# A mixture-of-experts stage: the second expert product from fp16 parts, with the splits of w2 placed in and ahead of the expert loop

## The chip, the cores and the metric

One core of one Trainium2 chip runs the whole program. The metric is the device time of one execution, in microseconds. The engines are TensorE (PE for its matmuls, PEld for its weight loads), VectorE (DVE), ScalarE (ACT), GpSimd (POOL) and SyncE (SP, which here issues every DMA). Each engine works through its own instructions in program order and waits on semaphores.

## What is computed

A block of three parts on 256 tokens (4 batches of 64, width 256), each added to the residual stream. The first is cross-attention with 16 heads over 1024 context vectors a batch. The second is a gated product with a bank of 2048 keys and values. The third, around which the change lies, is a mixture of 8 experts: each expert takes, of each batch, the 17 tokens with its highest router scores.

```python
def _L0_attn_ref(q, k, v):                     # the bank
    scores = jnp.einsum('btd,nd->btn', q, k)
    ...
    gated = jax.nn.gelu(scores / norm * sqrt_n, approximate=False)
    return jnp.einsum('btn,no->bto', gated, v)

def _L0_ffn_ref(x, router_w, w1, b1, w2, b2):  # the experts
    ...
    gate_vals, sel_idx = jax.lax.top_k(scores_t, capacity)
    tokens = x[b_idx, sel_idx]
    h = jnp.einsum('becd,edh->bech', tokens, w1) + b1[None, :, None, :]
    h = jax.nn.gelu(h, approximate=False)
    y = jnp.einsum('bech,ehd->becd', h, w2) + b2[None, :, None, :]
    gated = y * gate_vals[..., None]
    out = jnp.zeros_like(x).at[b_idx, sel_idx].add(gated)
```

w1 is 256 x 1024 and w2 is 1024 x 256 for each expert, 1 MB each in f32.

## The kernel before

The tokens are two tiles of 128. Many products are made from fp16 parts: an f32 operand a is kept as hi = fp16(a) and lo = fp16(a - hi), and a product is three fp16 matmuls, hi·hi, hi·lo and lo·hi (`PARTS`). ScalarE writes the hi part, VectorE or GpSimd the lo part.

The attention runs in 32 tiles until about 125 us of the span. The bank's stage follows, up to about 164 us, and does the two token tiles one after the other: scores (L647), squares and their sum (`bank_norm`, L924), GELU (`bank_gelu`, L929), transposes on TensorE (L655), their split (`bank_turned`, L938 on ScalarE, L1034 on VectorE) and the product with the values (`bank_values`, L662). Ahead of the second tile's scores stand the attention's output projection (L626), its norm, a transpose of the normalised tokens (`turn_x1`, L634), ScalarE's copy of that (`x1_turned`, L874) and VectorE's lo part (`x1_lo`); TensorE fills the time with `bank_values` of the first tile. Then come the router, the ranks and the gather, to about 173 us.

In the expert stage each expert has 68 slots (4 batches of 17 tokens, `AS`). Its first product (`expert_up`, L708) is 48 fp16 matmuls with w1 parts as weights and 68 columns moving. VectorE adds b1 (`add_b1`, L1250, two halves), ScalarE applies GELU (L1008, two halves) into `h_act`. The second product (`expert_down`, L735) is 8 f32 matmuls with the 68 columns of `h_act` as weights and 256 columns of w2 moving; the trace shows each as two instructions. VectorE scales the result by the slots' probabilities and adds the scaled b2 (L1272, `y_sb`); ScalarE scales b2 (L1013) and makes the hi part of the result (`result_hi`, L974), GpSimd its lo part (L493); `mix` (L746) scatters both into two banks of PSUM.

The loop over experts is written out per engine. In iteration e, TensorE does `expert_up(e+1)`, `turn_own(e+1)`, `expert_down(e)`, `mix(e-1)`. VectorE does `add_b1(e+1)`, `first_lo(e+2)` (two instructions of 128 x 1024, L1032) and the result of e. ScalarE does the GELU of e, the scaled b2, a copy for `mix` (L1017), `result_hi(e-1)` and `first_hi(e+3)` (two instructions, L968). So w1 of the first two experts is split in the bank's stage, with GpSimd making the lo parts (L450, L454), and the other six from just ahead of the loop on.

Weights arrive in four ring buffers: `region_0`, `region_k`, `region_c`, `region_q`. Each holds a w1 and a w2; `load_w1` is L301 and `load_w2` is L306. The third expert's pair goes to `region_c`, which is free only when the attention has ended.

## Time and profile before

| | |
|---|---|
| median of 3 runs | 223.14 us (222.76 to 224.01) |
| the profiled execution | 223.03 us, span 221.2 us |
| PE, PEld busy | 93%, 71% of the span |
| DVE, ACT, POOL busy | 56%, 65%, 55% |
| mean granted clock | 0.989 |

Busy shares are means over stages that differ: in the expert loop TensorE is busy nearly throughout and the other engines have gaps, while attention loads all five. The span is the time from the first to the last instruction; the execution's own time adds 1.8 us around it.

### The profile page before, as it was taken

How to read it: one execution, taken by the hardware profiler on the slowest of the kernel's cores; microseconds unless marked ns; L12 is line 12 of the kernel's file. 1: busy time of each engine (PE TensorE's matmuls, PEld its weight loads, DVE VectorE, ACT ScalarE, POOL GpSimd, SP SyncE). 2: the span in 40 equal slices, each digit the busy share in tenths (PEclk: the TensorE clock that was granted, in tenths of full speed). 3: DMA queues.
4: the chain of work that ended last, by engine and by line, in shares of the span. 5: the costliest groups of instructions: out<-in, count | busy, mean ns of one | idle time of the engine just before them, and what ended most of it. 6: DMA issues, size and time to landing. Idle time of an engine off the chain costs nothing.

```text
span 221.2 us, 5276 instructions
## 1 busy us (share of the span) xinstructions
PE 206.6 (93%) x2159; PEld 157.1 (71%) x2159; DVE 124.2 (56%) x232; ACT 143.4 (65%) x248; POOL 120.8 (55%) x96
## 2 busy tenths in 40 slices
PE   0799989999999999999999999999887899999994
PEld 0675546778777778787788779865866877777762
DVE  2257786667657485436696502521659666666502
ACT  2257789978988789766477776515656876665320
POOL 2026659999999999996816993340443011111110
PEclk9999999999999999999999999999997999999998
DMA  6999999899999798899539999964000049963001
GB/s 187 325 401 431 357 197 198 181 180 134 193 178 185 136 200 162 153 136 231 103 90 387 357 215 183 382 222 184 0 1 3 3 142 347 325 201 135 3 0 47
DMA packets 68209, 41.44 MB, mean 187 GB/s; under 512 B 54605, under 2 KB 64533, under 8 KB 67861
## 3 DMA queue, kind: packets, MB, share of 16 engines
q1 hardware_dynamic: 68184, 41.10, 74.2%
q8 instruction: 17, 0.28, 0.5%
q14 instruction: 8, 0.06, 0.1%
HBM read 27.21 MB, written 0.26 MB: 124 GB/s over the span
## 4 chain that ended last, share of the span: by engine, by line
PE 87%; DVE 3%; issue 3%; ACT 3%; POOL 2%; POOLq 0%; DVEq 0%; ACTq 0%
PE ps L597 19%; PE ps L561 18%; PE ps L735 13%; PE ps L708 6%; PE ps L503 5%; PE ps L647 5%; PE ps L522 4%; PE ps L662 3%; PE ps L528 2%; PE ps L615 2%; PE ps L626 2%; PE ps L582 2%; PE ps L655 1%; PE ps L746 1%; POOL region_a L454 1%
## 5 line engine op out<-in xcount | busy, mean ns | idle before, releaser
L1175 DVE TENSOR_REDUCE nmax<-ps 128x1 f32<-128x1024 f32 x32 | 39.2, 1224 | 26.0 <-PE ps L561 26.0
L597 PE MATMUL ps<-region_t,region_c 128*128 128x128 f16 x768 | 47.6, 219 | 0.0
L561 PE MATMUL ps<-region_x,region_q 128*128 128x512 f16 x192 | 46.5, 379 | 1.0 <-ACT region_p L898 1.0
L597 PEld LDWEIGHTS ps<-region_t,region_c 128*128 128x128 f16 x768 | 45.3, 98 | 3.0
L898 ACT ACTIVATE region_p<-ps,nbias 128x1024 f32<-128x1024 f32 x32 | 35.9, 1121 | 14.1 <-DVE nbias L1177 14.1
L420 POOL TENSOR_TENSOR region<-region_p,region 128x1024 f16<-128x1024 f32 x19 | 40.3, 2132 | 5.3 <-ACT region L883 4.8
L561 PEld LDWEIGHTS ps<-region_x,region_q 128*128 128x128 f16 x192 | 17.5, 98 | 18.0 <-issue 1.9
L1034 DVE TENSOR_TENSOR region_t<-ps,region_t 128x512 f16<-128x512 f32 x34 | 22.1, 686 | 7.7 <-ACT region_t L848 5.0
L493 POOL TENSOR_TENSOR region_t<-region_t 68x256 f16<-68x256 f32 x7 | 4.7, 671 | 39.1 <-ACT region_t L974 39.1
L883 ACT CAST region<-region_p 128x1024 f16<-128x1024 f32 x18 | 18.8, 1046 | 0.5
L848 ACT CAST region_t<-ps 128x512 f16<-128x512 f32 x26 | 13.9, 588 | 7.0 <-PE ps L503 7.0
L503 PEld LDWEIGHTS ps<-ident,region_p 128*128 128x128 f32 x104 | 12.0, 140 | 2.4
L503 PE MATMUL ps<-ident,region_p 128*128 128x128 f32 x104 | 13.6, 274 | 0.0
L390 POOL TENSOR_TENSOR region_c<-ctx_in,region_c 128x1024 f16<-128x1024 f32 x4 | 8.5, 2132 | 6.8 <-ACT region_c L851 6.7
L662 PE MATMUL ps<-region_v,region_t 128*128 128x256 f16 x96 | 11.6, 272 | 0.6 <-DVE region_t L1034 0.6
L427 POOL TENSOR_SCALAR region_k<-region_k 128x1024 f32<-128x1024 f32 x4 | 11.1, 2777 | 0.0
L1250 DVE SCALAR_TENSOR_TENSOR region_t<-ps,b1T 128x272 f32<-128x272 f32 x16 | 7.1, 442 | 6.8 <-PE ps L708 6.7
L662 PEld LDWEIGHTS ps<-region_v,region_t 128*128 128x128 f16 x96 | 9.3, 98 | 2.1 <-issue 0.6
L1272 DVE SCALAR_TENSOR_TENSOR region_t<-ps,slot_prob,region_p 68x256 f32<-68x256 f32 x8 | 3.8, 480 | 12.3 <-PE ps L735 12.3
L647 PE MATMUL ps<-region,wk_sb 128*128 128x512 f16 x48 | 10.7, 379 | 0.0
L522 PE MATMUL ps<-xT,region_a 128*128 128x256 f32 x32 | 9.3, 442 | 0.0
L1017 ACT CAST region<-ps 68x256 f16<-68x256 f32 x7 | 2.5, 363 | 10.1 <-PE ps L746 10.1
...
## 6 DMA issues: line engine op xcount, KB each, us to landing
...
```

Source lines behind the costliest of these rows:

```text
L420: pool.tensor_tensor(staged[:, slot(key), 1], src, staged[:, slot(key), 0], ALU.subtract).then_inc(part_lo, 1)
L503: mm = pe.transpose(dst, src, idn)
L522: mm = pe.matmul(dst[:, (mm_ % 2) * TOK:(mm_ % 2 + 1) * TOK], wq_sb[:, c, mm_ * P:(mm_ + 1) * P], xT[:, c, :], start=(c == 0), stop=(c == ...
L561: mm = pe.matmul(score_ps(g)[:, half * BANK:(half + 1) * BANK], qt[:, qw, b, 2 * t:2 * t + 2, :], ctxT[:, b % 2, cw, half * BANK:(half + 1 ...
L597: mm = pe.matmul(bank(1, PV)[:, q * P:(q + 1) * P], ctx_sb[:, b, cw, c], pT[:, g % TURNED, pw, c, :], start=(c == 0 and cw + pw == 0), sto ...
L647: mm = pe.matmul(bank(j, n), xT_split[:, xw, c, j * P:(j + 1) * P], kT[:, n, kw, c, :], start=(c == 0 and xw + kw == 0), stop=(c == DC - 1 ...
L662: mm = pe.matmul(bank(j, 0)[:, 0:D], actT[:, aw, j, i, :], v_split[:, vw, i * D:(i + 1) * D], start=(i == 0 and aw + vw == 0), stop=(i == ...
L735: mm = pe.matmul(result_ps(e), h_act[:, e % 2, m, :], w2_sb[e % RING][:, m, :], start=(m == 0), stop=(m == HC - 1))
L883: act.copy(staged[:, slot(key), 0], src).then_inc(part_hi, 1)
L898: act.activation(probs[:, g % 3, :], score_ps(g), ACT.Exp, bias=nbias[:, g:g + 1], accum_out=den[:, g:g + 1]).then_inc(exped, 1)
L1034: return dve.tensor_tensor(dst, src, hi, ALU.subtract)
L1175: dve.tensor_reduce(nmax[:, g:g + 1], score_ps(g), AX.X, ALU.max, negate=True).then_inc(nmax_ok, 1)
```

## The change

`expert_down` multiplies from fp16 parts: 24 fp16 matmuls take the place of 8 in f32. For that each w2 is split, hi on ScalarE (`second_hi`) and lo on VectorE (`second_lo`), in two instructions of 128 x 1024 each, and the output of GELU is split by GpSimd (`split_hidden`, four instructions an expert). The scaling of b2 goes from ScalarE to GpSimd. The w2 of experts 0 to 3 and the w1 of expert 2 are split in the bank's stage; w1 3 to 7 and w2 4 to 7 in the loop, in pieces. The split w2 reuse ring buffers and the context's buffer, and `load_w2` waits accordingly. w1 has four split buffers instead of three, the third of them where Wo was.

```diff
         w1_split = [halves(r).rearrange("p w (c h) -> p w c h", c=DC)
-                    for r in (region_x[:, :], region_a[:, 2048:4096], region_v[:, 0:2048])]
+                    for r in (region_x[:, :], region_a[:, 2048:4096], wo_sb[:, :, :].rearrange("p m d -> p (m d)"),
+                              region_v[:, 0:2048])]
...
+        ring_w2 = [r[:, 2048:4096] for r in rings]
+        ctx_flat = ctx_in32[:, :, :, :].rearrange("p b c d -> p (b c d)")
+        w2_raw = ring_w2 + [ring_w2[3], ctx_flat, ring_w2[3], ctx_flat]
+        w2_split = [halves(r) for r in (ctx_flat, ring_w2[0], ring_w2[1], ring_w2[2], region_v[:, 2048:4096],
+                                        ring_w2[0], ring_w2[1], ring_w2[2])]
...
+                if e == RING:
+                    sp.wait_ge(w2_lo, 2 * RING)
+                elif e == RING + 1:
+                    sp.wait_ge(y_ps, 1)
+                elif e > RING + 1:
+                    sp.wait_ge(w2_lo, 2 * (e - 1))
+                sp.dma_start(w2_raw[e].rearrange("p (m d) -> p m d", m=HC), w2[e].rearrange("(m p) d -> p m d", p=P)).then_inc(w2_in[e], 16)
...
+            def result_lo(e):
                 pool.wait_ge(y_hi, e + 1)
...
+            def scale_bias(e):
+                pool.tensor_scalar(b2_bc[:, e, :], b2_bc[:, e, :], slot_prob[:, e:e + 1], None, ALU.mult).then_inc(b2_scaled, 1)
+            def split_hidden(e):
+                if e >= 2:
+                    pool.wait_ge(y_ps, e - 1)
+                for half in range(2):
+                    ms = slice(4 * half, 4 * half + 4)
+                    pool.wait_ge(hid_ok, 2 * e + half + 1)
+                    link(pool.tensor_copy(h_split[:, 0, e % 2, ms, :], h_act[:, e % 2, ms, :]))
+                    pool.tensor_tensor(h_split[:, 1, e % 2, ms, :], h_act[:, e % 2, ms, :], h_split[:, 0, e % 2, ms, :],
+                                       ALU.subtract).then_inc(h_lo, 1)
+            pool.wait_ge(b2_in, 16)
+            pool.wait_ge(slot_ok, 1)
+            scale_bias(0)
+            split_hidden(0)
+            for e in range(E):
+                if e:
+                    result_lo(e - 1)
+                if e + 1 < E:
+                    split_hidden(e + 1)
+                    scale_bias(e + 1)
...
-                pe.wait_ge(w2_in[e % RING], 16 * (e // RING + 1))
-                pe.wait_ge(hid_ok, 2 * (e + 1))
+                pe.wait_ge(w2_lo, 2 * (e + 1))
+                pe.wait_ge(h_lo, 2 * (e + 1))
...
                 for m in range(HC):
-                    mm = pe.matmul(result_ps(e), h_act[:, e % 2, m, :], w2_sb[e % RING][:, m, :],
-                                   start=(m == 0), stop=(m == HC - 1))
+                    for hw, ww in PARTS:
+                        mm = pe.matmul(result_ps(e), h_split[:, hw, e % 2, m, :], w2_split[e][:, ww, m * D:(m + 1) * D],
+                                       start=(m == 0 and hw + ww == 0), stop=(m == HC - 1 and hw == 1))
...
+                if e >= RING:
+                    act.wait_ge(hid_ps, 2 * (e - RING + 1))
+                elif e == 3:
+                    act.wait_ge(bank_out, NJ)
                 elif e == 2:
-                    act.wait_ge(bank_out, NJ)
+                    act.wait_ge(wo_ps, NJ)
...
+            def second_hi(e, pieces=range(2)):
+                act.wait_ge(w2_in[e], 16)
+                if e == 0:
+                    act.wait_ge(ctx_lo, B)
+                elif e < RING:
+                    act.wait_ge(w2_lo, 2 * e)
+                elif e == RING:
+                    act.wait_ge(bank_out, NJ)
+                else:
+                    act.wait_ge(y_ps, e - RING + 1)
+                for n in pieces:
+                    cols = slice(1024 * n, 1024 * (n + 1))
+                    act.mul(w2_split[e][:, 0, cols], w2_raw[e][:, cols], WSCALE).then_inc(w2_hi, 1)
             first_hi(0)
+            second_hi(0)
...
             bank_norm(0, range(4))
             load_table(ACT.Gelu)
             recip_copy(GROUPS - 1)
+            second_hi(1, [0])
             for n in range(4):
                 bank_gelu(0, n)
             bank_turned(0, (0, 1))
             act.wait_ge(vp_ps, 1)
             act.copy(aT[:, 0:4, :], bank(1, 0)).then_inc(vp_out, 1)
+            second_hi(1, [1])
             bank_turned(0, (2, 3))
             first_hi(1)
+            first_hi(2)
+            second_hi(2, [0])
             x1_turned(1)
+            second_hi(2, [1])
             bank_norm(1, range(4))
+            second_hi(3, [0])
             bank_gelu(1, 0)
             bank_gelu(1, 1)
             bank_turned(1, (0,))
             bank_gelu(1, 2)
             bank_turned(1, (1,))
             bank_gelu(1, 3)
+            second_hi(3, [1])
...
                 if e:
                     result_hi(e - 1)
-                if e + 3 < E:
-                    first_hi(e + 3)
+                if e == 0:
+                    first_hi(3)
+                if e == 1:
+                    first_hi(4)
+                    second_hi(4, [0])
+                if e == 2:
+                    second_hi(4, [1])
+                    first_hi(5)
+                if e == 3:
+                    second_hi(5)
+                    first_hi(6, [0])
+                if e == 4:
+                    first_hi(6, [1])
+                    second_hi(6)
+                if e == 5:
+                    first_hi(7)
+                    second_hi(7, [0])
+                if e == 6:
+                    second_hi(7, [1])
...
+            def second_lo(e, pieces=range(2)):
+                for n in pieces:
+                    dve.wait_ge(w2_hi, 2 * e + n + 1)
+                    cols = slice(1024 * n, 1024 * (n + 1))
+                    lo_part(w2_split[e][:, 1, cols], w2_split[e][:, 0, cols], w2_raw[e][:, cols], WSCALE).then_inc(w2_lo, 1)
...
             scale_attended(GROUPS - 2) if (STEPS - 1 - 10) // GT < GROUPS - 2 else None
+            second_lo(0)
             mean_square(0)
+            second_lo(1, [0])
             scale_attended(GROUPS - 1)
             bank_turned(0, (0, 1))
...
+            second_lo(1, [1])
             residual1(1)
             normalise(x1, [1], variance(x1, [1]))
             x1_lo(1)
+            first_lo(2)
+            second_lo(2)
             mean_square(1)
...
             bank_turned(1, [1])
+            second_lo(3, [0])
             router_prob()
-            bank_turned(1, [2, 3])
+            bank_turned(1, [2])
+            second_lo(3, [1])
+            bank_turned(1, [3])
...
             for e in range(E):
                 if e + 1 < E:
                     add_b1(e + 1)
-                if e + 2 < E:
-                    first_lo(e + 2)
+                if e == 0:
+                    first_lo(3)
+                if e == 1:
+                    first_lo(4, [1])
+                    second_lo(4, [0])
+                if e == 2:
+                    first_lo(5)
+                if e == 3:
+                    second_lo(5, [1])
+                    first_lo(6, [0])
+                if e == 4:
+                    second_lo(6)
+                if e == 5:
+                    first_lo(7, [1])
+                    second_lo(7, [0])
                 dve.wait_ge(y_ps, e + 1)
                 dve.wait_ge(b2_scaled, e + 1)
                 if e >= 2:
                     dve.wait_ge(y_lo, e - 1)
-                dve.scalar_tensor_tensor(out=y_sb[:, e % 2, :], in0=result_ps(e), scalar=slot_prob[:, e:e + 1],
+                dve.scalar_tensor_tensor(out=y_sb[:, e % 2, :], in0=result_ps(e), scalar=slot_scaled[:, e:e + 1],
                                          in1=b2_bc[:, e, :], op0=ALU.mult, op1=ALU.add).then_inc(y_ok, 1)
+                if e == 0:
+                    first_lo(4, [0])
+                if e == 1:
+                    second_lo(4, [1])
+                if e == 2:
+                    second_lo(5, [0])
+                if e == 3:
+                    first_lo(6, [1])
+                if e == 4:
+                    first_lo(7, [0])
+                if e == 5:
+                    second_lo(7, [1])
```

ScalarE in the bank's stage, at the end of the first tile and the start of the second. Rows of before; `region_a<-region_k` is `first_hi(1)`, `wk_sb<-ps 128x2x128` is `x1_turned(1)`:

```order
L982 COPY region_w<-ps 128x512
L938 CAST region_t<-ps 128x512 x2
L968 ACTIVATE region_a<-region_k 128x1024 x2
L874 CAST wk_sb<-ps 128x2x128
L924 ACTIVATE region_t,ssq<-ps 128x512 x4
L929 ACTIVATE region_t<-ps,rnorm 128x512 x2
```

The same place now; `wo_sb<-region_c` is `first_hi(2)`, `region_k<-region_c` is `second_hi(2)`, `region_c<-region_q` is `second_hi(3)`:

```order
L1032 COPY region_w<-ps 128x512
L1016 ACTIVATE region<-region_k 128x1024
L971 CAST region_t<-ps 128x512 x2
L1003 ACTIVATE region_a<-region_k 128x1024 x2
L1003 ACTIVATE wo_sb<-region_c 128x1024 x2
L1016 ACTIVATE region_k<-region_c 128x1024
L907 CAST wk_sb<-ps 128x2x128
L1016 ACTIVATE region_k<-region_c 128x1024
L957 ACTIVATE region_t,ssq<-ps 128x512 x4
L1016 ACTIVATE region_c<-region_q 128x1024
```

`x1_turned(1)` now stands behind three more instructions that read `region_c`, the third ring buffer.

VectorE in the expert loop, one iteration and the next result. Before (L1250 is `add_b1`, L1032 `first_lo`, L1272 the result):

```order
L1272 SCALAR_TENSOR_TENSOR region_t<-ps,slot_prob,region_p 68x256
L1250 SCALAR_TENSOR_TENSOR region_t<-ps,b1T 128x272 x2
L1032 SCALAR_TENSOR_TENSOR region_a<-region,region_a 128x1024 x2
L1272 SCALAR_TENSOR_TENSOR region_t<-ps,slot_prob,region_p 68x256
L1250 SCALAR_TENSOR_TENSOR region_t<-ps,b1T 128x272 x2
L1032 SCALAR_TENSOR_TENSOR region_v<-region_k,region_v 128x1024 x2
```

Now (L1331 is `add_b1`, L1100 a lo part, L1366 the result; `region_a` and `wo_sb` take w1 parts, `region` a w2 part):

```order
L1366 SCALAR_TENSOR_TENSOR region_t<-ps,slot_scaled,region_p 68x256
L1100 SCALAR_TENSOR_TENSOR region_v<-region_q,region_v 128x1024
L1331 SCALAR_TENSOR_TENSOR region_t<-ps,b1T 128x272 x2
L1100 SCALAR_TENSOR_TENSOR region_a<-region_k,region_a 128x1024 x2
L1366 SCALAR_TENSOR_TENSOR region_t<-ps,slot_scaled,region_p 68x256
L1100 SCALAR_TENSOR_TENSOR region<-ctx_in,region 128x1024
L1331 SCALAR_TENSOR_TENSOR region_t<-ps,b1T 128x272 x2
```

Two lo parts stand ahead of each result as before, and a third one now stands between the result and the next `add_b1`.

ScalarE in the same iterations. Before (L1008 is GELU, L1017 the copy for `mix`, L974 `result_hi`, L968 `first_hi`):

```order
L1008 ACTIVATE region_t<-region_t 128x272 x2
L1013 ACTIVATE region_p<-region_p,slot_prob 68x256
L1017 CAST region<-ps 68x256
L974 CAST region_t<-region_t 68x256
L968 ACTIVATE region_v<-region_k 128x1024 x2
L1008 ACTIVATE region_t<-region_t 128x272 x2
```

Now (L1063 is GELU, L1068 the copy, L1023 `result_hi`, L1003 `first_hi`, L1016 `second_hi`):

```order
L1016 ACTIVATE region_v<-region_q 128x1024
L1003 ACTIVATE region_a<-region_k 128x1024 x2
L1063 ACTIVATE region_t<-region_t 128x272 x2
L1068 CAST region<-ps 68x256
L1023 CAST region_t<-region_t 68x256
L1016 ACTIVATE region<-ctx_in 128x1024 x2
L1003 ACTIVATE wo_sb<-region_c 128x1024
```

Every hi part of the loop from expert 4 on is queued behind a `result_hi`, three of them between one `result_hi` and the next GELU.

## Rows read from the trace of the kernel before

**Rows 1.** Page, part 4: shares of the chain of waits that ended last.

```profile
PE 87%; DVE 3%; issue 3%; ACT 3%; POOL 2%; POOLq 0%; DVEq 0%; ACTq 0%
```

**Rows 2.** Chain of waits within one expert: start us, us, engine, line, times.

```profile
185.41 0.44 PE ps L746 x4
185.85 1.48 PE ps L708 x48
187.33 0.11 PE ps L725 x2
187.44 3.46 PE ps L735 x16
```

**Rows 3.** Chain of waits: twelve fp16 matmuls with 256 columns moving.

```profile
146.10 1.31 PE ps L662 x12
```

**Rows 4.** Timeline of one expert: start us, us, engine, line, operation.

```profile
185.44 0.48 DVE L1272 SCALAR_TENSOR_TENSOR region_t<-ps,slot_prob,region_p 68x256 f32<-68x256 f32 x1 [0.86 <-PE ps L735]
...
186.21 0.40 ACT L974 CAST region_t<-region_t 68x256 f16<-68x256 f32 x1
...
186.51 2.00 ACT L968 ACTIVATE region_v<-region_k 128x1024 f16<-128x1024 f32 x2
...
186.69 0.67 POOL L493 TENSOR_TENSOR region_t<-region_t 68x256 f16<-68x256 f32 x1 [4.64 <-ACT region_t L974]
...
187.36 0.44 DVE L1250 SCALAR_TENSOR_TENSOR region_t<-ps,b1T 128x272 f32<-128x272 f32 x1 [0.30 <-PE ps L708]
...
187.72 2.35 DVE L1032 SCALAR_TENSOR_TENSOR region_a<-region,region_a 128x1024 f16<-128x1024 f32 x2
...
190.94 0.48 DVE L1272 SCALAR_TENSOR_TENSOR region_t<-ps,slot_prob,region_p 68x256 f32<-68x256 f32 x1 [0.86 <-PE ps L735]
```

**Rows 5.** Groups by line, GpSimd: busy us, mean ns of one, idle before.

```profile
L427 POOL TENSOR_SCALAR region_k<-region_k 128x1024 f32<-128x1024 f32 x4 | 11.1, 2777 | 0.0
...
L429 POOL CAST region_v<-region_k 128x1024 f16<-128x1024 f32 x4 | 4.2, 1041 | 0.0
...
L454 POOL TENSOR_TENSOR region_x<-region,region_x 128x1024 f16<-128x1024 f32 x2 | 4.2, 2129 | 0.0
...
L411 POOL CAST ident<-ident 128x128 f16<-128x128 f32 x1 | 0.3, 290 | 0.1
```

**Rows 6.** Timeline: the first GELU; first, sixth and last result row of VectorE.

```profile
174.99 0.89 ACT L1008 ACTIVATE region_t<-region_t 128x272 f32<-128x272 f32 x2
...
180.38 0.48 DVE L1272 SCALAR_TENSOR_TENSOR region_t<-ps,slot_prob,region_p 68x256 f32<-68x256 f32 x1 [1.38 <-PE ps L735]
...
207.44 0.48 DVE L1272 SCALAR_TENSOR_TENSOR region_t<-ps,slot_prob,region_p 68x256 f32<-68x256 f32 x1 [0.87 <-PE ps L735]
...
216.83 0.48 DVE L1272 SCALAR_TENSOR_TENSOR region_t<-ps,slot_prob,region_p 68x256 f32<-68x256 f32 x1 [3.41 <-PE ps L735]
```

**Rows 7.** Timeline of ScalarE in the bank's stage.

```profile
134.50 0.69 ACT L929 ACTIVATE region_t<-ps,rnorm 128x512 f32<-128x512 f32 x1 [1.69 <-POOL rnorm L458]
...
140.25 2.01 ACT L968 ACTIVATE region_a<-region_k 128x1024 f16<-128x1024 f32 x2
...
146.14 0.37 ACT L874 CAST wk_sb<-ps 128x256 f16<-128x256 f32 x1 [3.87 <-PE ps L634]
```

**Rows 8.** Timeline of GpSimd, 129 to 134 us.

```profile
129.66 4.22 POOL L454 TENSOR_TENSOR region_x<-region,region_x 128x1024 f16<-128x1024 f32 x2
```

**Rows 9.** DMA of the third w2: ns, start; us to landing.

```profile
L306 SPq DMA_DIRECT2D region_c<-in_L_ffn_w_dram x1: 1146/1146/1146, 136.3 to 136.3; - x1
...
DMA to landing us min/median/max: 11.7/11.7/11.7
```

**Rows 10.** Chain of waits: bank scores of the second token tile begin.

```profile
147.41 0.65 PE ps L647 x3
```

**Rows 11.** Windows: us, busy (x) by engine, then clock, DMA share, GB/s.

```profile
164.00:168.00 4.00, 1.90 (x12) 1.03 (x10) 3.41 (x13) 1.48 (x5) 1.71 (x4) 1.00 0.00 0
...
168.00:172.00 4.00, 4.00 (x93) 3.48 (x93) 3.62 (x12) 2.89 (x7) 0.67 (x1) 0.57 0.01 4
```

42 lines of the change are left out of this document (16 added, 26 removed).

## Prediction

> **What bounds the kernel now.** I read the shares of the chain of waits first. TensorE holds 87% of it [rows 1], so the chain says where TensorE's own work must shrink. The chain within one expert follows: mixing 0.44 us, first product 1.48, a small transpose 0.11, second product 3.46, and again [rows 2]. It has no wait in it, so the period is 0.44 + 1.48 + 0.11 + 3.46 = 5.49 us and TensorE sets it. The timeline of the same stretch shows what the other engines do meanwhile: VectorE's result rows start at 185.44 and 190.94, 5.50 apart, and ScalarE and VectorE fit their parts in between with time to spare [rows 4]. That spare time is what the change spends, so the second view is the one to argue from: which engine has to wait for which, in which order.
>
> **TensorE's part.** The second product is 16 instructions in 3.46 us. Afterwards it is 24 fp16 matmuls with 256 columns moving. A chunk of twelve of that size takes 1.31 us on the chain of waits, and each loads its own weights as the new ones will [rows 3]; 1.31 / 12 = 0.109 us. So 24 take 2.62 us, 0.84 less for each of 8 experts, 6.7 us in all. If nothing else were late the period would be 4.65 us. The price of a lighter weight load (68 columns) could only hide in that 0.109.
>
> **What the loop costs on the other engines.** For experts 1 to 5 the order of instructions makes a ring between ScalarE and VectorE. After result e, VectorE's next instruction is a lo part whose hi part ScalarE makes only after `result_hi(e)`, and `result_hi(e)` needs result e. Behind that lo part VectorE has `add_b1` and two more lo parts, and only then result e+1. Neither engine can go ahead of its own queue. Step by step from the start of one result: 0.48 for the result and 0.03 to ScalarE; `result_hi` holds ScalarE 0.30 (186.21 to 186.51); a hi part takes 1.05, half of 2.00 plus the end of the pipeline, and 0.04 to VectorE; a lo part 1.18 (2.35 / 2); `add_b1` twice at 0.36 (187.36 to 187.72) makes 0.72; two lo parts 2.35 [rows 4]. The sum is 0.48 + 0.03 + 0.30 + 1.09 + 1.18 + 0.72 + 2.35 = 6.15 us. This exceeds TensorE's 4.65 and also the 5.50 of before. TensorE's gain becomes a wait of about 1.5 us an expert.
>
> GpSimd's part must be bounded, since no row has it. A copy of 128 x 272 into fp16 lies between 0.29 us (128 columns) and 1.04 (1024 columns); the line between gives 0.41. A subtraction of that size lies between 0.67 (256 columns) [rows 4] and 2.13 (4.22 / 2, 1024 columns) [rows 8], and the same line gives 0.70. Scaling b2 (256 columns) lies between 0.29 and 2.78 (1024 columns) [rows 5]; a two-input operation of the size took 0.67, and against one at 1024 columns this form is 2.78 / 2.13 = 1.3 times dearer, so about 0.83. With 0.07 to close each copy, an expert's split is 2 x (0.41 + 0.07 + 0.70) = 2.36 us, and GpSimd's whole turn 2.36 + 0.83 + 0.67 = 3.86. That is below 6.15, so in the ring it is covered; without cover only the first and last expert pay for it. With 0.3 to 0.8 for the copy their sum moves by -0.4 to +1.6 us.
>
> **From the first result to the last.** Before, the results of experts 0, 5 and 7 start at 180.38, 207.44 and 216.83 [rows 6]. Afterwards GELU of expert 0 starts as before (174.99, or a little sooner, as `first_hi(2)` no longer stands ahead of it), its first half ends 0.4 later, GpSimd needs 2.36, the product 2.62: 180.4. The first result is not sooner, because the split (+2.4) eats what the product (-0.84) and the dropped waits for ScalarE's copy give. Five rings then put result 5 at 180.4 + 5 x 6.15 = 211.2. From there the last lo part of w2 stands ahead of `add_b1(7)`: 0.51 + 0.30 + 1.09 + 1.18, half an `add_b1` 0.48, GELU 0.46, split 2.36 + 0.04, product 2.62 + 0.04 = 9.1 us, so result 7 starts at 220.3 against 216.83. What follows it is unchanged. The loop costs +3.5 us.
>
> **The bank's stage.** Five hi pairs (10.5 us on ScalarE) and five lo pairs (12 us on VectorE) go in. I put each beside the idle time that it meets. `second_hi(0)` pushes the squares of the first tile by under 0.5 us, absorbed in the 1.69 that ScalarE waits for `rnorm` before 134.50; the first half of w2 1 fits in the same gap. `first_hi(1)` is at 140.25, and ScalarE then waits 3.87 us until 146.14, where `x1_turned(1)` starts [rows 7]. The third w1 pair and half of the third w2 go ahead of that instruction. They would fit if the data were there. But the third w2 was issued at 136.3 and landed 11.7 us later, at 148.0 [rows 9]. The change leaves SyncE's order and waits up to there alone, so I let it land at 148.0 again. Then `second_hi(2, [0])` runs from 148.1 and `x1_turned(1)` starts at 149.1 instead of 146.14, 2.95 late. The lo part behind it (0.8 us in all) releases the bank scores at 149.95; they began at 147.41 [rows 10]. TensorE has nothing ahead of them left: +2.55 us. If the transfer landed 2.5 us sooner the term would be 0; were it a microsecond later, 3.5.
>
> After that the insertions for w2 3 put `second_hi(3, [0])` (1.05) ahead of the second tile's GELU, where ScalarE waits 0.9 for `rnorm`: +0.15. The lo parts between `bank_turned` instructions take VectorE's gaps and reach TensorE's chunks within 0.3 us of when they are due; I count nothing and keep 0 to 0.5.
>
> **The clock.** From 164 to 168 us TensorE was busy 1.90 of 4 us at a granted clock of 1.00, and in the next 4 us the clock averaged 0.57 while TensorE was always busy [rows 11]. So it fell from the upper of the two levels (2.4 GHz) towards the lower (1.2 GHz), and the stretch lost 0.43 x 4 = 1.7 us. Around the new wait TensorE would be busy some 1.45 of 4 us, which is less than in the row after which it fell. The price is 0 if it stays and 1.7 if it falls; I take 1.7, by that row. In the ring TensorE is busy 4.65 of 6.15, 75%, far from that row, and I count nothing.
>
> **Sum.** 223.03 (the profiled execution, 0.1 below the median, so no correction) + 3.5 + 2.55 + 0.15 + 1.7 = 230.9 us, 3.5% slower.
>
> **Rivals.**
> A. *VectorE and GpSimd get in each other's way.* In the loop of before, GpSimd's only row (0.67 us) is over before VectorE's lo parts start, in each of the six experts, as at 186.69 and 187.72 [rows 4], so nothing in the trace has the two side by side. Now GpSimd works 3.86 us an expert and VectorE 3 x 1.18 us on lo parts, both operands in SBUF. If these exclude each other, the period is at least 3.86 + 3.54 = 7.4, which is 1.25 more than the ring, 6.2 over five. In the bank's stage `second_lo(0)` (2.4 us) meets GpSimd's 4.22 us of lo parts [rows 8], which `rnorm` follows, with 0.5 us of slack on TensorE: +1.9. This delay shrinks the wait for the third w2 to 0.65. Another 0.9 comes from `second_lo(3)` beside the router's exponential. 223.0 + 3.5 + 6.2 + 1.9 + 0.65 + 0.15 + 0.9 = 236.3 us.
> The Trainium skill says it so in "SBUF — State Buffer", Who interferes with whom: a VectorE instruction with two SBUF inputs contends with a GpSimd instruction that reads SBUF, and whichever starts first holds the shared interface for its whole length. No row here shows it; by that rule the time is this rival's.
> B. *The third w2 lands in time,* or TensorE finds other work, and the clock stays: 223.0 + 3.5 + 0.15 = 226.7 us. For it: 11.7 us is the time of one transfer behind others. Against: nothing ahead of it in the queue changes.
> C. *The loop stays bound by TensorE* and the kernel gets faster. This needs VectorE's lo part after a result not to wait for `result_hi`, that is a ring shorter than 4.65, and decides from 5.50 down. Then 223.0 - 6.7 + 0.9 (the first product starts later behind the split) + 2.7 = 219.9 us. Against it: the ring's terms are all rows of before, and the second lo part of a pair can't start before its hi part. The ring would have to be 1.5 us shorter than its own instructions.
>
> **How the numbers follow.** Forecast 0.55, with its own range 228.0 to 233.0 (no fall of the clock 229.2; GpSimd's bounds and a landing a microsecond later above). A 0.25, B 0.10, C 0.10, of which 0.03 ends between. The range 226.0 to 237.0 leaves out C, and of A what ends above it because the clock falls as well. Within 0.5% is about what a measurement of this kernel can't tell from no change. Faster by more than that is C without its middle, 0.07; no change 0.03; slower 0.90.
>
> **What would show it.** Right: VectorE's result rows of experts 1 to 5 are 6.1 to 6.3 us apart, VectorE idle some 1.5 us before the lo part that follows a result (released by ScalarE) and ScalarE idle some 1.9 us before `result_hi`; TensorE idle about 1.5 us an expert ahead of the second product, released by GpSimd's split; 24 matmuls in 2.62 us; ScalarE held by the DMA of the third w2 until 148, `x1_turned(1)` at 149.1, and TensorE idle 2.5 us before the second tile's scores, with the granted clock at 0.5 in the microseconds behind. GpSimd's subtraction at 0.70 speaks for the forecast; 1.5 us and more, or lo parts longer than 1.22, speak for A. Result rows 4.7 apart would make the whole argument wrong.

## Result: 3.1% slower, and the profile after

The changed kernel takes 230.23 us (median of 4 runs, 229.86 to 230.69) against 223.45 us for the kernel before (4 runs beside it, 222.76 to 224.01). The ratio is 1.0314, with a 95% interval of 1.0291 to 1.0337. The forecast was 230.9 us. The profiled execution took 229.86 us, with a span of 228.0 us against 221.2 before, so 6.8 us have to be found. Three of the terms that add up to 230.9 were off, one of them too low and two too high.

The page of the changed kernel, parts 1 and 4 (busy time and share of the span; shares of the chain of waits):

```profile
PE 201.1 (88%) x2223; PEld 159.7 (70%) x2223; DVE 145.3 (64%) x249; ACT 155.0 (68%) x256; POOL 160.7 (70%) x136
...
PE 69%; DVE 9%; issue 7%; ACT 5%; DMA 5%; POOL 3%; SPq 0%; ACTq 0%; POOLq 0%; DVEq 0%
```

TensorE has 5.5 us less to do (201.1 against 206.6), as the change intends, but it holds only 69% of the chain where it held 87% [rows 1]. What it lost went to VectorE (3 to 9%), DMA (0 to 5%), issue (3 to 7%), ScalarE (3 to 5%) and GpSimd (2 to 3%).

**The expert loop.** The timeline of the changed kernel, VectorE's result rows of experts 0, 5 and 7 (start us, us, engine, line, operation):

```profile
182.22 0.48 DVE L1366 SCALAR_TENSOR_TENSOR region_t<-ps,slot_scaled,region_p 68x256 f32<-68x256 f32 x1 [0.54 <-PE ps L768]
...
214.06 0.47 DVE L1366 SCALAR_TENSOR_TENSOR region_t<-ps,slot_scaled,region_p 68x256 f32<-68x256 f32 x1
...
223.54 0.48 DVE L1366 SCALAR_TENSOR_TENSOR region_t<-ps,slot_scaled,region_p 68x256 f32<-68x256 f32 x1 [4.32 <-PE ps L768]
```

From result 0 to result 5 it takes 31.84 us; it was 27.06 [rows 6]. That is +4.78. From result 5 to 7 it takes 9.48 against 9.39. One expert of the changed kernel, from the timelines of its four engines (in brackets the idle time before a row and what ended it):

```profile
194.86 0.47 DVE L1366 SCALAR_TENSOR_TENSOR region_t<-ps,slot_scaled,region_p 68x256 f32<-68x256 f32 x1
195.36 0.40 ACT L1023 CAST region_t<-region_t 68x256 f16<-68x256 f32 x1 [2.19 <-DVE region_t L1366]
195.93 0.70 POOL L515 TENSOR_TENSOR region_t<-region_t 128x272 f16<-128x272 f32 x1
196.73 2.78 PE L768 MATMUL ps<-region_c,region_t 128*68 128x256 f16 x24 [1.57 <-POOL region_t L515]
196.75 1.40 DVE L1100 SCALAR_TENSOR_TENSOR region<-ctx_in,region 128x1024 f16<-128x1024 f32 x1 [1.43 <-ACT region L1016]
197.50 1.18 POOL L504 TENSOR_TENSOR region_t<-region_t 68x256 f16<-68x256 f32 x1
198.77 1.21 DVE L1100 SCALAR_TENSOR_TENSOR region<-ctx_in,region 128x1024 f16<-128x1024 f32 x1
199.10 1.16 POOL L514 CAST region_t<-region_t 128x272 f16<-128x272 f32 x1 [0.42 <-ACT region_t L1063]
199.91 1.43 DVE L1100 SCALAR_TENSOR_TENSOR wo_sb<-region_c,wo_sb 128x1024 f16<-128x1024 f32 x1
200.34 1.55 POOL L515 TENSOR_TENSOR region_t<-region_t 128x272 f16<-128x272 f32 x1
201.26 0.47 DVE L1366 SCALAR_TENSOR_TENSOR region_t<-ps,slot_scaled,region_p 68x256 f32<-68x256 f32 x1
```

The ring of the forecast is there, wait by wait. ScalarE sits idle 2.19 us until the result, VectorE 1.43 us until ScalarE's hi part, and TensorE 1.57 us until GpSimd's split. The result rows are 6.40 apart (194.86 to 201.26), not 6.15. New is that equal rows have unequal lengths. GpSimd's subtraction takes 0.70 in one place and 1.55 in another, its copy 0.40 and 1.16, and a lo part 1.21 or 1.43. Each long one lies beside an operation of the other engine.

**The bank's stage.** The changed kernel's timelines, GpSimd (L469, `rnorm`), ScalarE and TensorE (L679, the bank scores of the second tile):

```profile
134.20 1.55 POOL L469 TENSOR_TENSOR rnorm<-msq,mhalf 128x1 f32<-128x1 f32 x1
135.84 2.42 ACT L962 ACTIVATE region_t<-ps,rnorm 128x512 f32<-128x512 f32 x4 [2.10 <-POOL rnorm L469]
...
147.80 1.06 ACT L1016 ACTIVATE region_k<-region_c 128x1024 f16<-128x1024 f32 x1 [0.81 <-DMA region_c<-in_L_ffn_w_dram]
148.76 0.35 ACT L907 CAST wk_sb<-ps 128x256 f16<-128x256 f32 x1
...
149.63 1.68 PE L679 MATMUL ps<-region,wk_sb 128*128 128x512 f16 x7 [0.97 <-DVE wk_sb L1102]
```

The third w2 was issued at 136.3 and landed 11.5 us later, so `second_hi(2, [0])` held `x1_turned(1)` until 148.76, and the scores began at 149.63 instead of 147.41 [rows 10]: +2.22. But TensorE waited only 0.97 us there. It had come to this place 1.26 us late (its turn of x1 stands at 146.92 instead of 145.66), and most of that starts at the first tile's GELU, which ran at 135.84 instead of 134.50 [rows 7], behind a power operation on a single column that took 1.55 us.

**The clock.** Windows of the changed kernel (busy time of TensorE, its weight loads, VectorE, ScalarE, GpSimd, then granted clock):

```profile
166.00:170.00 4.00, 2.14 (x15) 1.28 (x12) 3.37 (x12) 1.33 (x5) 1.71 (x4) 1.00 0.65 227
170.00:174.00 4.00, 4.00 (x105) 3.33 (x104) 3.77 (x13) 3.04 (x7) 0.67 (x1) 1.00 0.01 4
```

Before, TensorE was busy 1.90 of 4 us in 164 to 168, and the granted clock then averaged 0.57 over 168 to 172 [rows 11]. The same instructions stand about 2.15 us later now. The lull ahead of them is nearly as deep, 2.14 of 4 us, but in this execution the clock stays at 1.00. From the start of the gathering (TensorE's L720, L688 before) to the second half of expert 0's first product it takes 5.52 us (169.56 to 175.08), where it took 6.17 before (167.41 to 173.58). So the second half starts only 1.50 us late, although the gathering was 2.15 us late, and 0.65 us came back with the clock.

The account: 1.50 up to there, +0.34 to the first result (7.14 against 6.80), +4.78 in the ring, +0.09 behind it. That is 6.7 of the 6.8 us.

### The profile page after: what moved, and what is told of

It reads as the page before. It is cut to its first block, busy times and chain, and to the rows that moved or that the text cites. A ratio compares the mean times of both kernels' runs of the same rounds, so it can differ in the third digit from the quotient of the medians.

```text
span 228.0 us, 5487 instructions
## 1 busy us (share of the span) xinstructions
PE 201.1 (88%) x2223; PEld 159.7 (70%) x2223; DVE 145.3 (64%) x249; ACT 155.0 (68%) x256; POOL 160.7 (70%) x136
## 4 chain that ended last, share of the span: by engine, by line
PE 69%; DVE 9%; issue 7%; ACT 5%; DMA 5%; POOL 3%; SPq 0%; ACTq 0%; POOLq 0%; DVEq 0%
PE ps L629 19%; PE ps L593 18%; PE ps L535 5%; DMA region_c<-in_L_ffn_w_dram 5%; PE ps L679 5%; PE ps L554 4%; PE ps L768 4%; PE ps L694 3%; PE ps L560 2%; POOL region_t L515 2%; PE ps L658 2%; PE ps L614 2%; PE ps L740 1%; DVE region_t L1331 1%; DVE region_t L1366 1%
## 5 line engine op out<-in xcount | busy, mean ns | idle before, releaser
L515 POOL TENSOR_TENSOR region_t<-region_t 128x272 f16<-128x272 f32 x16 | 16.4, 1022 | 1.3
L514 POOL CAST region_t<-region_t 128x272 f16<-128x272 f32 x16 | 10.4, 649 | 3.8 <-ACT region_t L1063 3.2
L1023 ACT CAST region_t<-region_t 68x256 f16<-68x256 f32 x7 | 2.8, 404 | 13.6 <-DVE region_t L1366 13.6
L679 PE MATMUL ps<-region,wk_sb 128*128 128x512 f16 x48 | 10.7, 379 | 1.0 <-DVE wk_sb L1102 1.0
L1100 DVE SCALAR_TENSOR_TENSOR region_v<-region_q,region_v 128x1024 f16<-128x1024 f32 x6 | 8.5, 1428 | 3.3 <-ACT region_v L1003 1.8
L465 POOL TENSOR_TENSOR region_a<-region_k,region_a 128x1024 f16<-128x1024 f32 x2 | 5.0, 2522 | 7.5 <-ACT region_a L1003 6.9
```

The source lines that it names most:

```text
L515: pool.tensor_tensor(h_split[:, 1, e % 2, ms, :], h_act[:, e % 2, ms, :], h_split[:, 0, e % 2, ms, :], ALU.subtract).then_inc(h_lo, 1)
L679: mm = pe.matmul(bank(j, n), xT_split[:, xw, c, j * P:(j + 1) * P], kT[:, n, kw, c, :], start=(c == 0 and xw + kw == 0), stop=(c == DC - 1 ...
```

## Experiments

Theory R (ring): the order of ScalarE's and VectorE's queues sets the period; contention with GpSimd only adds to it. Rival A, from the forecast: GpSimd, slowed by VectorE, sets it. For the bank's stage the question is how the 2.22 us divide.

### Cutting the ring alone

```diff
+                if e == 1:
+                    first_hi(4, [0])
+                if e == 2:
+                    second_hi(4, [1])
+                ...
                 if e:
                     result_hi(e - 1)
...
                 if e == 1:
-                    first_hi(4)
+                    first_hi(4, [1])
                     second_hi(4, [0])
...
```

> In the loop of experts 1 to 6 the one hi part that VectorE asks for right after a result is made by ScalarE ahead of the high part of that result instead of behind it. Nothing is added or left out. Ring theory (the order of the two queues sets the period of 6.40 us): the ring is cut, VectorE's own work of one expert is then the next limit: a result 0.48, three lo parts at 1.41, add_b1 twice 0.36, in all 5.4 us at least if GpSimd is beside every lo part, and 4.8 us if it is beside none; result rows 4.9 to 5.5 us apart, the kernel 4.5 to 7.5 us faster than the changed kernel, 223 to 226 us. Rival (GpSimd's turn beside VectorE's lo parts sets the period): result rows stay 6.2 to 6.4 us apart and the kernel stays within 1 us of 230.2.

Measured: 233.84 us (4 runs), ratio to before 1.0471 (1.0437 to 1.0505). It is 3.6 us slower than the changed kernel, and neither theory had that. In the traces, results 0 to 7 take 44.35 us (184.01 to 228.36) instead of 41.32; the rest of the profiled execution's delay lies ahead of result 0. The timelines of this kernel, one expert, GpSimd and then VectorE's next result:

```profile
204.18 2.15 POOL L515 TENSOR_TENSOR region_t<-region_t 128x272 f16<-128x272 f32 x1
206.28 0.41 POOL L514 CAST region_t<-region_t 128x272 f16<-128x272 f32 x1
206.77 1.56 POOL L515 TENSOR_TENSOR region_t<-region_t 128x272 f16<-128x272 f32 x1
208.31 1.89 POOL L507 TENSOR_SCALAR region_p<-region_p,slot_prob 68x256 f32<-68x256 f32 x1
210.17 0.66 POOL L504 TENSOR_TENSOR region_t<-region_t 68x256 f16<-68x256 f32 x1
210.79 0.40 POOL L514 CAST region_t<-region_t 128x272 f16<-128x272 f32 x1
...
211.24 0.48 DVE L1374 SCALAR_TENSOR_TENSOR region_t<-ps,slot_scaled,region_p 68x256 f32<-68x256 f32 x1 [1.84 <-PE ps L768]
```

The ring is gone: no wait for ScalarE stands ahead of a lo part. But GpSimd has no idle time at all, and its six rows add up to 7.07 us, which is the period (204.16 to 211.24). Undisturbed, the same six take 0.41 + 0.70 + 0.41 + 0.70 + 0.92 + 0.67 = 3.81. Beside VectorE's three lo parts they are 3.26 us longer. In the ring VectorE's forced idle time had been GpSimd's undisturbed time.

### GpSimd's operations replaced by zeros

```diff
-                    link(pool.tensor_copy(h_split[:, 0, e % 2, ms, :], h_act[:, e % 2, ms, :]))
-                    pool.tensor_tensor(h_split[:, 1, ...], ..., ALU.subtract).then_inc(h_lo, 1)
+                    link(pool.memset(h_split[:, 0, e % 2, ms, :], 0.0))
+                    pool.memset(h_split[:, 1, e % 2, ms, :], 0.0).then_inc(h_lo, 1)
```
(and likewise for the scaling of b2 and `result_lo`)

> GpSimd's operations of the expert loop (the copy and subtraction of the split, the scaling of b2, the low part of the result) are replaced by writing zeros to the same tiles, so GpSimd reads nothing there; left out are the split of the hidden activations, the scaled b2 and the low part of the results. The orders of ScalarE, VectorE and TensorE are untouched. Ring theory: lo parts go back from 1.41 to about 1.2 us and the result rows of experts 1 to 5 to 6.1 or 6.2 us apart; the kernel is 1.5 to 3 us faster than the changed one, 227.3 to 228.7 us (1.2 from the period, the rest from the shorter split ahead of the first and the last product). Rival (GpSimd sets the period): the rows come down to between 4.7 and 5.2 us apart, and the kernel is 7 to 10 us faster, 220 to 223 us.

Measured: 226.21 us (4 runs), ratio 1.0127 (1.0091 to 1.0164), 4.0 us faster than the changed kernel. VectorE's timeline of this kernel:

```profile
193.87 0.47 DVE L1364 SCALAR_TENSOR_TENSOR region_t<-ps,slot_scaled,region_p 68x256 f32<-68x256 f32 x1
195.77 1.23 DVE L1098 SCALAR_TENSOR_TENSOR region<-ctx_in,region 128x1024 f16<-128x1024 f32 x1 [1.43 <-ACT region L1014]
...
197.61 1.21 DVE L1098 SCALAR_TENSOR_TENSOR region<-ctx_in,region 128x1024 f16<-128x1024 f32 x1
...
199.88 0.47 DVE L1364 SCALAR_TENSOR_TENSOR region_t<-ps,slot_scaled,region_p 68x256 f32<-68x256 f32 x1
```

All lo parts are back at 1.21 to 1.23, and the rows stand 6.01 apart, with the same idle 1.43 for ScalarE. So in the changed kernel the ring sets the period, 6.01 of 6.40, and contention adds 0.39. The gain was larger than expected since the period is 0.14 shorter than the forecast ring, 0.7 us over five, and the tail behind result 5 shrank by 1.1 us (GpSimd's split is on its path).

### Both edits together

> Both edits of the first two experiments together: the hi part ahead of the result's high part, and GpSimd's operations of the expert loop replaced by writing zeros (left out: the split of the hidden activations, the scaled b2, the low part of the results). With the first edit alone the result rows stood 7.08 us apart and GpSimd's rows filled all of it (1.89 + 0.66 + 0.40 + 2.15 + 0.41 + 1.56 = 7.07). Theory (with the ring cut, GpSimd's stretched turn was the limit): rows 4.7 to 5.0 us apart, VectorE or TensorE without idle time, the kernel 219 to 221.5 us. Rival (the new order of ScalarE is itself the cost): rows stay above 6 us apart, 226 us or more.

Measured: 218.53 us (4 runs), ratio 0.9773 (0.9734 to 0.9812). TensorE's timeline of this kernel, one expert (mixing, second product, the next mixing); no row has idle time before it:

```profile
196.35 0.60 PE L777 MATMUL ps<-region_t,region 68*128 68x256 f16 x4
...
198.39 2.78 PE L766 MATMUL ps<-region_v,region_t 128*68 128x256 f16 x24
201.01 0.60 PE L777 MATMUL ps<-region_t,region 68*128 68x256 f16 x4
```

TensorE's period is 4.66 us, which is the forecast's 4.65 for TensorE alone. The order of ScalarE in the first experiment is therefore no cost in itself; what made it slow was GpSimd. The two limits stand one behind the other: ring 6.0, GpSimd 7.1 when the ring is cut, and TensorE 4.65 when both are gone.

### Lo parts with one input

```diff
-                    lo_part(w2_split[e][:, 1, cols], w2_split[e][:, 0, cols], w2_raw[e][:, cols], WSCALE).then_inc(w2_lo, 1)
+                    dve.tensor_scalar(w2_split[e][:, 1, cols], w2_raw[e][:, cols], WSCALE, None, ALU.mult).then_inc(w2_lo, 1)
```
(in the expert loop, for w1 too, with the ring cut; the kernel leaves out the low parts of these weights)

> The ring cut as in the first experiment, GpSimd's work whole, but VectorE's lo parts in the expert loop read one tile of SBUF instead of two: a scaled copy of the weights into the same fp16 tile (left out: the low parts of the weights that the loop splits; they hold the scaled weight itself). Theory (GpSimd stands still while a VectorE operation with two SBUF operands runs): GpSimd's rows go back to 0.41, 0.70, 0.92 and 0.67 us, its turn to 3.8 to 4.2 us, result rows 4.7 to 5.2 us apart, 219 to 223 us. Rival (any VectorE operation beside GpSimd slows it, by its mere traffic): subtractions stay above 1.2 us and rows above 6 us apart, 226 us or more.

Measured: 222.87 us (10 runs), ratio 0.9984 (0.9961 to 1.0008). That is at the slow end of the theory's range. The timelines of this kernel, VectorE and GpSimd:

```profile
201.51 0.68 DVE L1168 TENSOR_SCALAR region_v<-region_q 128x1024 f16<-128x1024 f32 x1
...
199.41 1.09 POOL L504 TENSOR_TENSOR region_t<-region_t 68x256 f16<-68x256 f32 x1
...
200.94 0.70 POOL L515 TENSOR_TENSOR region_t<-region_t 128x272 f16<-128x272 f32 x1
201.59 0.88 POOL L514 CAST region_t<-region_t 128x272 f16<-128x272 f32 x1
...
203.23 1.27 POOL L507 TENSOR_SCALAR region_p<-region_p,slot_prob 68x256 f32<-68x256 f32 x1
```

The result rows are 5.05 apart, and GpSimd's six add up to 5.05 (1.09 + 0.41 + 0.70 + 0.88 + 0.70 + 1.27): it is still the limit. Both subtractions are at 0.70 again, but that is no proof of the theory, since hardly any VectorE conversion runs beside them here; an earlier one that meets such a row (at 187.05) takes 1.03. And the three rows that do meet one are 0.35 to 0.47 longer than alone, so one input does not end the contention, against the theory. The one-input form is also nearly twice as fast (0.68 against 1.21 for the same 1024 columns), so this run changed two things at once: number of inputs and length. It doesn't tell which of them helped. What these runs show together is a price: VectorE's rows cost GpSimd 3.26 us an expert in the first experiment (three lo parts) and 1.24 here.

The Trainium skill ("SBUF — State Buffer", Who interferes with whom) names two kinds of VectorE operation that contend with GpSimd: one with two SBUF inputs, and one in its fast two-port mode; whichever starts first is said to hold the interface for its whole length while the other fully blocks. A row at nearly double speed that still stretches GpSimd's fits the second kind. For a GpSimd row that starts under a lo part the traces agree: in the changed kernel's expert above such rows are 0.51 to 0.85 us longer (0.67 to 1.18, 0.40 to 1.16, 0.70 to 1.55), most of what is left of the lo part. Where the GpSimd row starts first they don't agree. Rows of the first experiment, one of GpSimd and one of VectorE:

```profile
186.18 3.21 POOL L507 TENSOR_SCALAR region_p<-region_p,slot_prob 68x256 f32<-68x256 f32 x1
...
200.60 1.72 DVE L1108 SCALAR_TENSOR_TENSOR wo_sb<-region_c,wo_sb 128x1024 f16<-128x1024 f32 x1
```

The scaling of b2 at 186.18 began 0.07 us before a lo part and still took 3.21 instead of 0.92, while that lo part and the one behind it kept their 1.21. The lo part at 196.75 in the changed kernel began under the same kind of row (0.92 us, started at 196.60) and took 1.40 instead of 1.22, a loss of 0.2 where a full block would cost 0.77. The lo part at 200.60 began 0.64 us before the end of a subtraction (199.68 to 201.24) and took 1.72, a loss of 0.5. So who starts first doesn't decide it in these rows: GpSimd loses most, and VectorE's loss runs from nothing to 0.5 us a row. What sets it is open.

### The bank's stage: two edits, alone and together

The first edit moves the third w2's hi parts behind `x1_turned(1)`, the second moves a lo part away from `rnorm` (`second_lo(1)` belongs to the second w2; the expectation writes w1):

```diff
-            second_hi(2, [0])
             x1_turned(1)
-            second_hi(2, [1])
+            second_hi(2)
...
-            second_lo(1, [0])
             scale_attended(GROUPS - 1)
+            second_lo(1, [0])
```

> ScalarE makes the high parts of the third w2 whole behind the second tile's first turned chunk instead of half of them ahead of it, so that this chunk no longer stands behind the transfer that lands at 147.8 us. Theory: of the 2.2 us by which the bank scores of the second tile start later than before (149.63 against 147.41), about 1.0 is this wait, and 1.2 comes from earlier in the stage; bank scores at 148.6 to 148.8, the kernel 0.7 to 1.2 us faster, 229.0 to 229.5 us. Rival one (the whole delay is the wait for the transfer): bank scores at 147.4 to 147.7, 2 us faster. Rival two (the delay is taken up later, or comes from before the transfer alone): 0 to 0.3 us.

> On VectorE the first lo part of the second w1 stands behind the scaling of the first tile's last group instead of ahead of it, so GpSimd's power for that tile's norm no longer runs beside it. Theory (the two slow each other when side by side): the power takes 0.56 us again instead of 1.55, the first GELU of the bank starts about 1 us sooner, at 134.8, and TensorE's chunk behind it too; but the second tile's scores stay bound by the transfer of the third w2, and the kernel gains 0 to 0.4 us, 229.8 to 230.3 us. Rival (TensorE's lateness there carries through by itself): bank scores 1 us sooner and the kernel 0.8 to 1.2 us faster.

Both were measured over 6 runs: 231.64 us (ratio 1.0374, 1.0351 to 1.0397) and 231.65 us (1.0377, 1.0350 to 1.0404). Neither is faster than the changed kernel; both medians are 1.3 to 1.4 us above it. The expectations had looked only at the bank scores. TensorE's timeline of the kernel with the first edit (L666 turns x1's last chunk, L679 are the scores):

```profile
147.76 0.44 PE L666 MATMUL ps<-ident,xn 128*128 128x128 f32 x2 [0.17 <-DVE xn L1119]
...
149.35 2.97 PE L679 MATMUL ps<-region,wk_sb 128*128 128x512 f16 x13
...
179.95 4.45 PE L768 MATMUL ps<-ctx_in,region_t 128*68 128x256 f16 x24 [1.41 <-POOL region_t L515]
```

From the turn to the scores it takes 1.59 us, where the changed kernel takes 2.71 (146.92 to 149.63) and the kernel before 1.59 too (145.66 to 147.25 in its timeline; the chain of rows 10 puts the scores 0.16 later). So the wait for the transfer is gone, and that is 1.1 us. It doesn't show in the time for two reasons. This execution was 0.8 us late from 15 us on, long before the edit: TensorE's product that starts at 8.6 us took 3.75 us, where the changed kernel's took 3.21 and another execution's 2.55. Why that differs stays open. And the clock fell twice. Windows of this kernel:

```profile
166.00:170.00 4.00, 2.14 (x13) 1.17 (x12) 3.40 (x12) 1.59 (x6) 1.71 (x4) 1.00 0.58 205
170.00:174.00 4.00, 4.00 (x90) 3.46 (x91) 3.57 (x12) 2.74 (x6) 0.67 (x1) 0.57 0.01 4
```

These are the same instructions at the same place as in the changed kernel, behind the same lull (2.14 of 4 us), and here the clock falls to 0.57. The gathering stretch takes 6.37 us instead of 5.52. Then expert 0's second product took 4.45 us instead of 2.78, at a granted clock of 0.57 in 180 to 184.

The kernel with the second edit, timelines of GpSimd and TensorE:

```profile
134.32 0.56 POOL L469 TENSOR_TENSOR rnorm<-msq,mhalf 128x1 f32<-128x1 f32 x1
...
149.73 5.35 PE L679 MATMUL ps<-region,wk_sb 128*128 128x512 f16 x24 [1.94 <-DVE wk_sb L1102]
```

`rnorm` takes 0.56 again, so the 1.55 was the lo part beside it. TensorE turns x1 at 146.05, 0.87 sooner, and then waits 1.94 instead of 0.97 for the same transfer, which landed at 147.9: scores at 149.73. Its six executions took 230.07 and 231.07 us at a mean clock of 0.997 and 231.54 to 232.21 below that. So in the scores each cause hides the other.

> The two edits of the bank's stage together: the third w2's high parts behind the second tile's turned chunk, and the first lo part of the second w1 behind the scaling. Theory (the delay of 2.2 us at the second tile's scores is the sum of the power slowed beside a lo part, 0.9 to 1.2 us, and the wait for the transfer, 1.0 us; each edit alone hid behind the other or behind an earlier shift): bank scores 3.4 to 3.6 us behind the last turned chunk of x1 instead of 2.7... that is, at 147.5 to 147.9 us if nothing before is late, and the kernel 1.5 to 2.2 us faster than the changed one at the same clock. Rival (a sooner TensorE only waits for something else, or the clock falls for it): less than 0.7 us.

Measured: 229.23 us (6 runs, 228.23 to 231.85), ratio 1.0273 (1.0234 to 1.0313); its profiled execution has 228.87. TensorE's timeline and the windows as above (`rnorm` takes 0.57 here):

```profile
147.35 5.35 PE L679 MATMUL ps<-region,wk_sb 128*128 128x512 f16 x24 [0.15 <-DVE wk_sb L1101]
...
164.00:168.00 4.00, 2.14 (x12) 1.22 (x11) 3.40 (x12) 1.48 (x5) 1.71 (x4) 0.86 0.59 208
168.00:172.00 4.00, 4.00 (x88) 3.46 (x87) 3.58 (x12) 2.87 (x7) 0.68 (x1) 0.72 0.01 4
```

The scores begin at 147.35, 2.28 sooner than in the changed kernel and where they were before. But not all of that comes from the edits: this execution was already 0.41 us ahead at the first tile's scores (124.32 against 124.73), before either edit acts. Counted from the first tile's scores, the second tile's begin after 22.50 us in the kernel before (124.75 to 147.25), 24.90 in the changed kernel, 23.83 with the first edit and 23.03 with both. So the transfer is worth 1.1 us, the slowed `rnorm` 0.8 behind it, and 0.5 of the 2.4 us remains. 0.3 of that rest stands at the turn again: `x1_turned(1)` starts 1.04 us after TensorE's turn (146.48) instead of 0.48, because the two hi parts of `first_hi(2)`, which the change also put ahead of it, hold ScalarE until then.

The time improved by only 1.0 to 1.2 us against the medians of the changed kernel. The granted clock falls to 0.86 and 0.72 in 164 to 172, the gathering stretch takes 6.47 us instead of 5.52, and result 7 starts at 222.20, only 1.34 sooner than 223.54. Of 2.28 us the clock took back 0.94. All six executions of this kernel have a mean clock of 0.992 or less.

### The changed kernel again

> The changed kernel as it is, beside the next kernels on one chip. In the last series two kernels with a small edit in the bank's stage took 231.6 us; their executions at a mean granted clock of 0.997 took 230.1 to 231.1, those at 0.982 to 0.985 took 231.2 to 232.2. Theory (a fall of the clock comes in some executions of this program, whatever the edit): here too some executions are at 0.98 to 0.99 and 1.5 to 2 us longer than those at 0.997. Rival (the edits brought the fall): all stay at 0.995 or more and within 229.8 and 230.8.

Measured: 230.38 us (6 runs), ratio 1.0340 (1.0299 to 1.0382). Four executions at a mean granted clock of 0.997 or more took 229.59 to 230.49 us, two at 0.985 took 232.09 and 232.24. So some executions of the same program lose clock and are about 2 us longer, as the theory said. Where in the program these two lose it isn't known, so that the clock alone costs the 2 us is not shown. The first bank edit had 0.985 in all six executions (231.22 to 232.11), which is half a microsecond less than the changed kernel at that clock. In the kernel before, the mean clock does not sort the times: its 9 executions at 0.999 or more took 222.79 to 224.25 us (median 223.03), the 45 at 0.988 to 0.992 took 222.62 to 224.54 (median 222.99). What decides it from one execution to the next stays open.

### Two versions drawn from this

The second product stays in fp16 for experts 0 to 4. That leaves two lo parts an expert in the loop, each made from a hi part of the expert before (no ring). ScalarE writes the high part of the hidden activations itself, so GpSimd has three rows an expert instead of six.

```diff
+    SPLIT = 5
...
+                    if e < SPLIT:
+                        act.activation(h_split[:, 0, e % 2, ...], h_in[:, e % 2, ...], ACT.Gelu).then_inc(h_hi, 1)
...
-                    link(pool.tensor_copy(h_split[:, 0, e % 2, ms, :], h_act[:, e % 2, ms, :]))
...
+                if e == 0:
+                    first_hi(3)
+                    first_hi(4)
+                if e == 1:
+                    second_hi(4)
+                if 2 <= e <= 4:
+                    first_hi(e + 3)
```

> A version drawn from the findings. The second product is made from fp16 parts for experts 0 to 4 only, and as before for 5 to 7; so the loop has two lo parts an expert instead of three, each asked for a whole expert after its hi part (no ring). GpSimd makes only the low part of the hidden activations and of the results: their high part is a second GELU of ScalarE straight into fp16, and ScalarE scales b2 as before the change. The bank's stage has the order of the two bank edits together. Theory (ring cut, GpSimd at 2 x 0.70 + 0.67 + two lo parts of 1.13 = 4.3 us at most, ScalarE at 4 x 0.36 + 0.36 + 0.35 + 0.41 + 2.1 = 4.7, TensorE at 4.65): the first result at 180.2 to 181.0, the next four 4.7 to 4.9 us apart, the last three 5.5; result 7 at 215.5 to 217, the kernel 221.7 to 223.3 us, 0 to 1.3 us faster than before the change. Rival (a GpSimd or ScalarE stretch still sets the period, 5.5 us or more for the first five): 224.5 us or more.

Measured: 223.44 us (12 runs), ratio 1.0023 (1.0002 to 1.0043), which can hardly be told from the time before the change. Its timelines, ScalarE and TensorE:

```profile
178.44 1.99 ACT L1003 ACTIVATE region_x<-region 128x1024 f16<-128x1024 f32 x2
180.34 0.41 ACT L1064 ACTIVATE region_t<-region_t 128x272 f32<-128x272 f32 x1
...
183.59 4.45 PE L768 MATMUL ps<-region,region_t 128*68 128x256 f16 x24 [0.87 <-issue]
```

Results 1 to 4 stand 4.65 to 4.67 apart, as forecast. The step from result 0 (179.90) to result 1 (188.07) takes 8.17: the hi parts of the fourth and fifth w1 (176.54 and 178.44) stand ahead of expert 1's GELU, and the product behind the gap runs at the lower clock (0.57 in 184 to 188, where TensorE had been busy 1.91 of the 4 us before).

```diff
             load_table(ACT.Gelu)
+            first_hi(3, [0])
             gathered(1, [0])
+            first_hi(3, [1])
...
-                if e == 0:
-                    first_hi(3)
-                    first_hi(4)
...
+                if e == 1:
+                    first_hi(4)
                 act.wait_ge(ownT_ps, e + 1)
```

> The last version with two pieces of ScalarE's order changed. There the result rows of experts 1 to 4 stood 4.65 us apart as forecast, but the step from the first result to the second took 8.17 us: the fourth and fifth w1's high parts (4.0 us) stood ahead of expert 1's GELU, whose input was ready at 176.4 and which ran at 180.34, and the second product behind it ran at the lower clock (4.45 us instead of 2.6). Now the fourth w1's high parts fill ScalarE's gaps around the gathering (idle 1.27 us before 172.19, 1.72 before 174.59), and the fifth's stand behind expert 1's GELU. Theory (that order alone cost the step): result 1 at 184.6 instead of 188.07, all results 3 to 3.5 us sooner, the kernel 219.7 to 220.8 us, 1.0 to 1.5% faster than the kernel before the change. Rival (the low clock is the cause and stays, or the gathering is pushed back by the same amount): 222 us or more.

Measured: 220.08 us (5 runs, 219.10 to 220.45), ratio 0.9851 (0.9821 to 0.9882). This is 1.5% less than the kernel before the change, with the whole interval below 1, and 4% less than the changed kernel. VectorE's timeline:

```profile
180.79 0.48 DVE L1354 SCALAR_TENSOR_TENSOR region_t<-ps,slot_scaled,region_p 68x256 f32<-68x256 f32 x1 [0.24 <-PE ps L768]
...
185.02 0.48 DVE L1354 SCALAR_TENSOR_TENSOR region_t<-ps,slot_scaled,region_p 68x256 f32<-68x256 f32 x1
...
213.88 0.48 DVE L1354 SCALAR_TENSOR_TENSOR region_t<-ps,slot_prob,region_p 68x256 f32<-68x256 f32 x1 [3.41 <-PE ps L764]
```

The first step is 4.23 instead of 8.17, the next 4.65, and result 7 starts 3.06 us sooner than in the last version. The gathering was pushed back a little: result 0 is 0.89 later. Against 216.83 before [rows 6] result 7 is 2.95 us sooner.

## Why the prediction held, and where it did not

**TensorE's part: right.** The 24 fp16 matmuls take 2.62 us from their first start to the next group's (196.73 to 199.35 in the changed kernel), and the period without other limits is 4.66.

**The ring: right in mechanism, mis-sized.** Every wait of it is in the trace. Its own length was put at 6.15 and is 6.01, since lo parts follow each other every 1.13 us and not every 1.18. Contention adds 0.39, which the forecast counted at nothing. Five rings were forecast at 30.75 us and are 31.84 (6.24 and four times 6.40), so they cost 4.78 over the 27.06 of before instead of 3.7. With the first result (+0.34) and the tail (+0.09, forecast -0.3) the term "the loop costs +3.5" came to 5.2. The step that failed is the lo part's price beside GpSimd's rows: it was left at its undisturbed length, and two of the three in a period are 0.2 us longer. GpSimd's own prices were right only for a row alone. The copy and the subtraction were forecast at 0.41 and 0.70 and are 1.16 and 1.55 beside a lo part; within the ring this is covered.

**The bank's stage: right sum, part of the cause.** +2.55 was forecast, +2.22 came. The transfer landed at 147.8 (148.0 was forecast), and `x1_turned(1)` ran at 148.76 against 149.1. But the edits show two causes, the transfer (1.1 us) and the first tile's `rnorm`, slowed from 0.56 to 1.55 by a lo part (0.8), with 0.5 left that neither removes. With the second edit alone the scores stand at 149.73: the transfer by itself costs the whole delay, which is what the forecast worked out. The forecast had no term for `rnorm`. Rival A had one, with the note that it shrinks the wait for the transfer, but for another lo part: `second_lo(0)` made GpSimd's 4.22 us into 4.60, and it was the first half of `second_lo(1)` that met `rnorm`.

**The clock: a fall that didn't come, at too high a price.** The step "it falls after the new wait, +1.7" took 1.45 of 4 us busy around the wait. The trace has 3.03 of 4 in 147 to 151, and the clock stayed at 1.00. The kernel with the second bank edit has 2.06 of 4 in the same window, near the 1.90 that the forecast went by, and there too it stayed at 1.00. So a window like that is no ground for a fall, and the lull at the gathering says the same: 2.14 of 4 us, with a fall behind it in the kernel with the first bank edit and in the one with both, and none in the changed one. The price was too high as well: the gathering stretch takes 5.52 us without a fall and 6.17, 6.37 and 6.47 with one, so 0.65 to 0.95 instead of 1.7. And the forecast overlooked that the kernel before already pays such a fall at 168 to 172. In the profiled execution this term was -0.65 instead of +1.7.

**Luck.** The three errors add up to the distance between the forecast 7.9 and the found 6.7: the loop +1.7, the bank's stage -0.55 (2.15 at the gathering against 2.55 + 0.15), the clock -2.35. The loop and the clock are each further off than the 0.7 us between 230.9 and 230.2; that the total came so close is luck. The direction and the main cause are not: the ring is in the trace with its waits and 6.01 of its 6.15 us.

**The rivals.** A was not the case as a whole (6.40, not 7.4 or more), but both signs that the forecast named for it came, subtractions of 1.55 and lo parts of 1.43: its mechanism is real and its bound is close to what the loop costs once the ring is cut: 7.08. The forecast weighed it as an alternative to the ring, where it was a second limit right behind it. B's time (226.7) was missed by the loop and the bank's stage, though the clock stayed, as B had it. C's condition, a ring cut, needs GpSimd relieved as well: then the loop does reach 4.65.
